# Four slots in place of two for the last feed-forward weights, and the attention tail emitted ahead of the projections

### What is the reference?

```python
xn = layernorm(x)                                # x: (4, 8192, 1024)
# attention
k = fft(xn @ Wk.T + bk); v = fft(xn @ Wv.T + bv); q = fft(xn @ Wq.T + bq)
queried = cumsum(k * v, axis=1) * conj(q)
queried = queried / (1e-9 + norm(queried))       # norm over the last axis
attn = real(ifft(queried)) / sqrt(1024)
# feed-forward: w(k) is +1 where the boolean k is true, -1 elsewhere
h = s0 * (concat([xn, -xn]) @ w(k0))             # k0: 2048 x 4096
h = s1 * ((relu(h) * 2) @ w(k1))                 # k1: 4096 x 4096
h = s2 * ((relu(h) * 2) @ w(k2))                 # k2: 4096 x 1024
out = x + attn + h
```

### Which lines change?

Two things change. In phase A's iterations the tail of tile `it - 2` is emitted ahead of the projections of tile `it - 1`, on all engines. In phase B the ring `w2ring` has four slots of 128 x 1024 in place of two, with four semaphores; four chunks are loaded ahead, and the load of chunk c + 4 follows the matmuls of chunk c.

```diff
-    s_w2 = [Ctr("s_w2a"), Ctr("s_w2b")]
+    s_w2 = [Ctr("s_w2a"), Ctr("s_w2b"), Ctr("s_w2c"), Ctr("s_w2d")]
...
             a_fk[it] = emit_prep(it, x_own, xn_dram, "xn_dram")
             emit_next_xload()
+        if it >= 2:
+            emit_tail(it - 2)
         if 1 <= it <= NST:
             emit_projwaves(it - 1, False, a_fk[it - 1])
-        if it >= 2:
-            emit_tail(it - 2)
         emit_conv_tasks(4)
...
-    w2ring = mk_sb(es_b, "w2ring", [128, 2 * D], BF16)
+    w2ring = mk_sb(es_b, "w2ring", [128, 4 * D], BF16)
...
-        for c in range(2):
+        for c in range(4):
             @block.gpsimd
             def _(g, c=c):
-                dstep(g, "pool", s_w2[c % 2], [], [f"w2r{c % 2}"],
-                      lambda: g.dma_start(w2ring[:, (c % 2) * D:(c % 2 + 1) * D],
+                dstep(g, "pool", s_w2[c % 4], [], [f"w2r{c % 4}"],
+                      lambda: g.dma_start(w2ring[:, (c % 4) * D:(c % 4 + 1) * D],
                                           k2u.ap()[c * 128:(c + 1) * 128, :]))
...
         for c in range(NF1):
             @block.tensor
             def _(te, c=c):
-                dep_wait(te, "pe", [f"w2r{c % 2}", f"r1_{c}"], [])
+                dep_wait(te, "pe", [f"w2r{c % 4}", f"r1_{c}"], [])
...
-                            w2ring[:, (c % 2) * D + h * 512:(c % 2) * D + (h + 1) * 512],
+                            w2ring[:, (c % 4) * D + h * 512:(c % 4) * D + (h + 1) * 512],
...
-            if c + 2 < NF1:
+            if c + 4 < NF1:
                 @block.gpsimd
                 def _(g, c=c):
-                    dstep(g, "pool", s_w2[c % 2], [], [f"w2r{c % 2}"],
-                          lambda: g.dma_start(w2ring[:, (c % 2) * D:(c % 2 + 1) * D],
-                                              k2u.ap()[(c + 2) * 128:(c + 3) * 128, :]))
+                    dstep(g, "pool", s_w2[c % 4], [], [f"w2r{c % 4}"],
+                          lambda: g.dma_start(w2ring[:, (c % 4) * D:(c % 4 + 1) * D],
+                                              k2u.ap()[(c + 4) * 128:(c + 5) * 128, :]))
```

More of the change, by code:

```diff
@@ L940, in _ @@
             def _(v, c=c):
-                step(v, "dve", s_dve, [f"w2r{c % 2}"], [f"w2r{c % 2}"],
-                     lambda: v.tensor_scalar(w2ring[:, (c % 2) * D:(c % 2 + 1) * D],
-                                             w2ring[:, (c % 2) * D:(c % 2 + 1) * D],
+                step(v, "dve", s_dve, [f"w2r{c % 4}"], [f"w2r{c % 4}"],
+                     lambda: v.tensor_scalar(w2ring[:, (c % 4) * D:(c % 4 + 1) * D],
+                                             w2ring[:, (c % 4) * D:(c % 4 + 1) * D],
                                              2.0, -1.0, op0=OP.mult, op1=OP.add))
@@ L957, in _ @@
                             reg.ap[:, h * 512:(h + 1) * 512], lhsT,
-                            w2ring[:, (c % 2) * D + h * 512:(c % 2) * D + (h + 1) * 512],
+                            w2ring[:, (c % 4) * D + h * 512:(c % 4) * D + (h + 1) * 512],
                             start=(c == 0), stop=(c == NF1 - 1))
                 v = s_pe.inc(inst)
-                record(s_pe, v, [f"w2r{c % 2}", f"r1_{c}"], [])
-            if c + 2 < NF1:
+                record(s_pe, v, [f"w2r{c % 4}", f"r1_{c}"], [])
+            if c + 4 < NF1:
                 @block.gpsimd
                 def _(g, c=c):
-                    dstep(g, "pool", s_w2[c % 2], [], [f"w2r{c % 2}"],
-                          lambda: g.dma_start(w2ring[:, (c % 2) * D:(c % 2 + 1) * D],
-                                              k2u.ap()[(c + 2) * 128:(c + 3) * 128, :]))
+                    dstep(g, "pool", s_w2[c % 4], [], [f"w2r{c % 4}"],
+                          lambda: g.dma_start(w2ring[:, (c % 4) * D:(c % 4 + 1) * D],
+                                              k2u.ap()[(c + 4) * 128:(c + 5) * 128, :]))
                 @block.vector
                 def _(v, c=c):
-                    step(v, "dve", s_dve, [f"w2r{c % 2}"], [f"w2r{c % 2}"],
-                         lambda: v.tensor_scalar(w2ring[:, (c % 2) * D:(c % 2 + 1) * D],
-                                                 w2ring[:, (c % 2) * D:(c % 2 + 1) * D],
+                    step(v, "dve", s_dve, [f"w2r{c % 4}"], [f"w2r{c % 4}"],
+                         lambda: v.tensor_scalar(w2ring[:, (c % 4) * D:(c % 4 + 1) * D],
+                                                 w2ring[:, (c % 4) * D:(c % 4 + 1) * D],
                                                  2.0, -1.0, op0=OP.mult, op1=OP.add))
```

### What does the profiler show before the change?

How to read it: one execution, slowest core, us unless ns; L and a number is a source line. 1 busy time by engine, 2 the same in 40 slices (tenths; PEclk the granted TensorE clock), 3 DMA queues, 4 the chain that set the end, 5 groups by cost and what they waited for, 6 DMA issues and landing times.

```text
span 4709.6 us, 43116 instructions; the slowest of 8 cores (4659.7 to 4709.6 us)
## 1 busy us (share of the span) xinstructions
PE 3729.2 (79%) x16256; PEld 1558.1 (33%) x16256; DVE 1107.6 (24%) x1666; ACT 1072.8 (23%) x1424; POOL 637.7 (14%) x810
## 2 busy tenths in 40 slices
PE   5466766657673998899699789879969978987996
PEld 2222222222221443344244234334424433433442
DVE  0034435555543011111111111111120111111111
ACT  4623332334343310211021031021103102112110
POOL 0010104443332001000100100100010010010001
PEclk9688888878887999999899999999989999999999
DMA  4265662223313343333333233324332422333342
GB/s 72 47 137 121 136 111 48 54 54 64 57 32 128 86 150 112 104 144 131 120 107 144 94 120 144 116 98 147 137 127 90 152 94 104 147 123 105 125 148 85
DMA packets 370092, 508.25 MB, mean 108 GB/s; under 512 B 252128, under 2 KB 254176, under 8 KB 336096
## 3 DMA queue, kind: packets, MB, share of 16 engines
q0 software_dynamic: 97632, 375.43, 24.8%
q1 hardware_dynamic: 258432, 88.11, 8.6%
q10 hardware_dynamic: 13824, 41.95, 2.4%
HBM read 276.84 MB, written 67.11 MB: 73 GB/s over the span
## 4 chain that ended last, share of the span: by engine, by line
PE 60%; DMA 16%; DVE 10%; issue 8%; ACT 3%; SPq 1%; ACTq 0%; DVEq 0%; POOLq 0%; POOL 0%
PE pd L900 30%; PE pd L524 10%; PE pd L856 9%; DMA w2ring<-k2u 7%; PE pd L956 6%; DMA w1r<-w1s 6%; PE pd L529 2%; DVE stats_t L447 1%; PE pd L292 1%; DVE w1r L918 1%; DVE w2ring L972 1%; DVE tb L646 1%; DMA k0s<-conv_o 1%; SPq L823 1%; DVE kvI_t L630 1%
## 5 line engine op out<-in xcount | busy, mean ns | idle before, releaser
L900 PE MATMUL pd<-r_t,w1r 128*128 128x512 bf16 x8192 | 1786.9, 379 | 56.0 <-DVE w1r L918 38.2
L900 PEld LDWEIGHTS pd<-r_t,w1r 128*128 128x128 bf16 x8192 | 791.8, 98 | 1051.1 <-issue 125.3
L918 DVE TENSOR_SCALAR w1r<-w1r 128x4096 bf16<-128x4096 bf16 x240 | 294.4, 1227 | 1948.4 <-DMA w1r<-w1s 1948.4
L956 PE MATMUL pd<-w2ring,r_t 128*128 128x512 bf16 x2048 | 519.8, 404 | 269.9 <-DVE w2ring L972 261.2
L856 PE MATMUL pd<-xn_f,K0d_t 128*128 128x512 bf16 x2048 | 462.3, 389 | 116.6 <-DVE bx_t L989 57.3
L926 ACT ACTIVATE r_t<-pd,s_scales 128x512 bf16<-128x512 f32 x256 | 175.9, 687 | 1151.6 <-PE pd L900 1150.8
L913 POOL DMA_DIRECT2D w1r<-w1s x240 | 129.2, 539 | 2207.6 <-PE pd L900 2003.5
L956 PEld LDWEIGHTS pd<-w2ring,r_t 128*128 128x128 bf16 x2048 | 195.5, 102 | 593.1 <-issue 427.7
L856 PEld LDWEIGHTS pd<-xn_f,K0d_t 128*128 128x128 bf16 x2048 | 203.5, 100 | 376.5 <-issue 148.9
L870 ACT ACT_TABLE_LOAD x64 | 82.1, 1283 | 904.4 <-issue 569.3
L524 PE MATMUL pd<-xn_f,AkR 128*128 128x512 bf16 x512 | 136.2, 414 | 180.3 <-ACT pkR L543 90.0
(11 more groups left out here) (146 smaller groups left out, 2332.3 us busy)
## 6 DMA issues: line engine op xcount, KB each, us to landing
w1r<-w1s POOLq DMA_DIRECT2D x256, 1024.0 KB, 4.8
w2ring<-k2u POOLq DMA_DIRECT2D x256, 256.0 KB, 2.6
conv_t<-k0u POOLq DMA_DIRECT2D x64, 256.0 KB, 8.5
w1s<-k1u SPq DMA_DIRECT2D x32, 512.0 KB, 5.8
bx_t<-x_own ACTq DMA_DIRECT2D x32, 512.0 KB, 6.5
out<-bx_t ACTq DMA_DIRECT2D x32, 512.0 KB, 2.6
x_t<-x_extra POOLq DMA_DIRECT2D x8, 1024.0 KB, 12.7
xne_dram<-xn_t SPq DMA_DIRECT2D x8, 1024.0 KB, 5.6
```

The source lines that it names most:

```text
L900: inst = te.matmul(reg.ap, w1ring[c % 2][:, k * 128:(k + 1) * 128], r0_t[:, k * TST:(k + 1) * TST], start=(k == 0), stop=(k == NF0 - 1))
L918: lambda: v.tensor_scalar(w1ring[c % 2][:], w1ring[c % 2][:], 2.0, -1.0, op0=OP.mult, op1=OP.add))
L956: inst = te.matmul(reg.ap[:, h * 512:(h + 1) * 512], lhsT, w2ring[:, (c % 2) * D + h * 512:(c % 2) * D + (h + 1) * 512], start=(c == 0), s ...
```

### How long did it take before?

| What | Value |
|---|---|
| Time, median of 3 runs | 4703.71 us (4686.95 to 5172.76) |
| Profiled execution, its own time | 4711.19 us |
| Profiled execution, span of the slowest core | 4709.6 us |
| Spans of the 8 cores | 4659.7 to 4709.6 us |
| TensorE matmuls busy | 3729.2 us (79%) |
| VectorE / ScalarE / GpSimd busy | 1107.6 / 1072.8 / 637.7 us |
| TensorE matmuls at L900, busy and idle before | 1786.9 and 56.0 us |
| TensorE matmuls at L856, busy and idle before | 462.3 and 116.6 us |
| DMA, mean rate over the span | 108 GB/s |
| Mean granted TensorE clock, all cores | 0.918 to 0.924 |

### What was expected?

It took TensorE to be bound by the two-slot weight ring in each tile's last matmul. 4704 us, less 320 for the ring, plus 38 for the tail, gave 4422, say 4425 us; range 4375 to 4490 us.

### Faster or slower?

The edit saved 5.1% of the run time.

The changed kernel takes 4458.97 us, median of 9 runs, against 4703.64 us for the kernel before: a ratio of 0.9493, 95% interval 0.9477 to 0.9509, so 5.1% faster. The forecast was 4425 us with a range of 4375 to 4490 us. In some executions the cores of one die or of both get a lower TensorE clock and take longer: medians count these in, while ratios, their intervals and single times leave them out. (The executions that the ratio counts have medians of 4458 and 4694 us.)

What follows compares the result with a forecast made beforehand.

Steps and rivals of the forecast that it cites:

- That two slots bound the last matmul: Phase B's last matmul: 16 matmuls run 3.61 us, but pairs start 5.71 us apart, leaving about 2.1 us idle.
- The size of that term, 320 us: Phase B's last matmul: four slots save 40 us in each of eight stages, 320 us.
- That four slots are enough though the loads come faster: Phase B's last matmul: a reload has 5.2 us, takes up to 5 us, so the wait vanishes bar late loads.
- That the earlier tail costs 35 to 40 us: Phase A's attention iterations: the moved tail costs 5 us in each of 7 to 8 iterations, 35 to 40 us.
- the forecast's 20: Phase A: 20 us without projections from the VectorE chain's end to the fifth projection, against 14.8 us before.
- the forecast's 38: Phase A: the cost of the moved tail as entered in the forecast's sum, 38 us.
- The rival, a denser stage at half clock and 4845 us: Phase B's last matmul: half clock, 0.43 us a matmul, stage 110 us, kernel 4845 us; chance of over 2% slower 0.01.

### Why was the prediction right, and which of its terms was not?

**The main cause.** The kernel got faster because the last feed-forward matmul no longer waits for its weights. With the four-slot ring alone it took 4375.33 us against 4696.63 us, 321 us less. With the earlier tail alone it took 4788.2 us, 92 us more. The two together gave 4459 us, so the tail's move gave back over a quarter of the ring's gain.

**That two slots bound the last matmul: right.** The forecast read from the timeline that 16 matmuls take 3.61 us but the next 16 start only 5.71 us after them, since a slot's reload has just one other chunk, 1.73 us, to hide behind. With three slots the round stayed 5.72 us and held 24 matmuls; with four TensorE ran 256 matmuls in 55.41 us without a gap. Idle time ahead of this matmul went 269.9, 53.0, 11.7 us for two, three, four slots.

**The size of that term, 320 us: right, 321 us with the ring alone.** It was taken from the length of a stage (97.5 us against 55.4 us of matmuls) and not from idle time alone. That mattered: on the slowest core 258.2 us of idle time went, and 75.4 us of busy time with it, because between the gaps some matmuls had run at half clock. The idle column by itself would have promised 260 us. That 320 came so close owes something to rounding: the stage's 42.1 us, taken as 40, make 337 us in eight stages. The trace read was that of the slowest core, which waited longest for its weights (261 us, the others 245 to 255); in the mean of the eight cores the part from the first of these matmuls on got 317 us shorter.

**That four slots are enough though the loads come faster: right.** The forecast allowed up to 5 us for a reload against 3.3 us from issue to use, with 5.2 us to hide it. The stage's traffic rose from 97 to 166 GB/s, and the median load still landed 2.6 us after its issue, as before. All eight cores waited 3 to 4.3 us in all for weights at this matmul, where they had waited 245 to 261 us.

**That the earlier tail costs 35 to 40 us: the step that failed, too small by more than half (84 us on top of the four-slot ring, 92 us alone).** The forecast saw that the tail would wait for the whole VectorE chain behind the projections, from the products to the spectrum that the tail turns back (it does, 34.6 us each time, 276.7 us over eight tiles), that ScalarE is not free until some 10 us after the chain (9.5: the chain ends at 1116.60, the first eviction starts at 1126.12), and that blocks then follow at 4 us (1126.12, 1130.14, 1134.16, 1138.19). It took these for all that stands between chain and projections, 20 us in place of the 14.8 us of the kernel before. Measured are 26.5 us: 35.1 us from the chain's end to the next tile's fifth projection, the one that waits for ScalarE, less 8.6 us for the four projections ahead of it. What it left out is SyncE's queue. The move changes the order there too, and puts the tail's stores behind eight transposing loads that hold the queue for 12.13 us. With two output buffers, the third block then waits 7.5 to 10.1 us for the first one's store, in each of six iterations, and ScalarE and TensorE wait behind it. With only those loads moved behind the stores, the kernel took 4399.93 us (one execution), 59 us less than 4459, and the time between chain and fifth projection, without the four projections, was 19.2 us, the forecast's 20.

**What is left of the tail's cost.** Without the queue's part, the seven distances between the ends of two chains are 38.0 us longer than before in sum. That this is the forecast's 38 is chance, for it is not spread as it said, 5 us in each iteration. The common distance grows by only 2.5 us (102.6 to 105.1): 4.4 us more pass up to the fifth projection (19.2 against 14.8 in the kernel before), but its eight matmuls then take 1.90 us in place of 3.55. The first distance grows by some 15 us (90.4 to 105.2), as by the order of the program a tail now stands in it and none did before, and the last by 9 (93.7 to 102.9). Nor is it the cost in time. Behind the last chain less of the tail is left to do, and the stretch from there to the first of the last feed-forward matmuls got 6.4 us shorter in the changed kernel (mean of the eight cores, 365.9 to 359.5 us), so that of 91.2 us at the chains some 85 reach phase B. With the loads behind the stores the tail's move cost 25 us (4399.93 against 4375.33 with the ring alone), less than the forecast's 38.

**The rival, a denser stage at half clock and 4845 us: wrong.** The granted clock of the dense stage is 1.00, against 0.95 with the gaps, and its matmuls take 0.22 us each (55.41 us for 256), not 0.43.

**The sum.** 4704 - 321 + 92 = 4475 us; by the ratios, 0.9307 x 1.0197 x 4704 = 4464 us; measured 4459. The forecast's 4425 us was low by 34 us: the tail's underestimate (92 - 38 = 54), less the 16 us by which the two parts together stay under their sum, less 4 us of rounding and in the ring's term. The range held it because it was wide enough upward, not because the tail had been understood.

### What carries over to other kernels?

Size a ring of streamed tiles by one comparison: the way of a reload, from the last use of a slot to the converted data (here 4.0 us, not the 2.6 us to landing), against (slots - 1) times the work per slot (here 1.73 us). Two slots are enough only if one slot's work covers the whole way. The page "Trainium Kernel Development and Optimization" of the Trainium skill, Best Practices, says "Double-buffer for performance: Overlap DMA with compute"; here two buffers overlapped under half of the way (1.73 of 4.0 us), and it took four to hide all of it.

When a block of code is moved in program order, write down the new order of every queue, the DMA-issuing one too. Long issues ahead of a store of a double-buffered tile stop the engine that fills it.

Take the worth of a removed wait from the length of the stage, not from the idle column, when gaps pull TensorE's clock down.

### What was not expected of the hardware?

- Loads of 256 KB (written), issued up to four ahead, did not slow each other: a median of 2.6 us to landing with 97 GB/s in the stage and with 166.
- Eight transposing loads held SyncE's queue for 10.6 to 12.3 us on the changed kernel's slowest core, 1.3 to 1.5 us each in the mean, while a plain store's issue there is 0.32 us. Whether the loads that follow are held by their own data or by the making of the transfers was not tried.
- Idle time of TensorE cost more than its length here: in the two-slot kernel 258 us of removed idle time brought 75 us of busy time with it.
